# Causal masking of the exponentials by GpSimd in place of a masking product on TensorE, in a decoder layer

### What does this kernel compute?

```python
scores = jnp.einsum('bqhd,bkhd->bhqk', Q, Kp) / jnp.sqrt(jnp.float32(HD))
if causal:
    mask = jnp.tril(jnp.ones((Sq, Sk), bool))
    scores = jnp.where(mask, scores, -jnp.inf)
a = jax.nn.softmax(scores, axis=-1)
o = jnp.einsum('bhqk,bkhd->bqhd', a, V).reshape(Bq, Sq, Dm)
...
x = _layernorm(x + _attn(x, x, x, ..., True), ln1_g, ln1_b)
x = _layernorm(x + _attn(x, encoder_output, encoder_output, ..., False), ln2_g, ln2_b)
x = _layernorm(x + _moe(x, router_w, router_b, e_w1, e_b1, e_w2, e_b2), ln3_g, ln3_b)
```

### Which lines change?

The mask of the score pass is no longer added by a product. Once the exponentials of a self tile are all written, GpSimd writes zeros into the half above the diagonal of the four diagonal blocks of 128x128 in `probs`, in place, with one `affine_select`, and "weigh" waits for that in place of the last exponential. The mask of the max pass (L1004) stays. The planner is told of the GpSimd step with 1150 ns and of the shorter products, so that the order of all events is laid out anew.

```diff
             keys = S if kind else S - kt * P
-            pe = len(js) * self.pe_cols(keys) + (0 if kind else 55 * len(js))
+            pe = len(js) * self.pe_cols(keys)
             ...
             if last:
                 d["exp", n, kt] = self.a_slots[-1]
+                if kind == 0:
+                    self.order.append(("mask", n, kt))
+                    d["exp", n, kt] = self.use("pool", self.a_slots[-1] + self.HOP, 1150)
...
-                    nc.gpsimd.memset(mask_k[:, :], 0.0).then_inc(const_made, 1)
...
-                    nc.gpsimd.affine_select(out=mask_k[:, :], in_=mask_k[:, :], compare_op=ALU.is_ge, fill=NEG, base=0,
-                                            pattern=[[1, P]], channel_multiplier=-1).then_inc(const_made, 1)
...
+                elif k == "mask":
+
+                    n, kt = ev[1:]
+                    pool.wait_ge(a_free, NO.a["score", n, kt, score_groups(0, kt)[-1], True] + 1)
+                    diagonal = probs[NO.tile[n, kt] % 2][:, :, kt * P:(kt + 1) * P]
+                    nc.gpsimd.affine_select(out=diagonal, in_=diagonal, compare_op=ALU.is_ge, fill=0.0, base=0,
+                                            pattern=[[0, G], [1, P]], channel_multiplier=-1).then_inc(masked, 1)
...
                         last = nc.tensor.matmul(bank[:, i * cols:(i + 1) * cols], lhs, q_stack[kind][0:KM, G * u + j, q0:S],
-                                                start=True, stop=bool(kind))
-                        if kind == 0:
-                            last = nc.tensor.matmul(bank[:, i * cols:i * cols + P], ident_b[:, :], mask_k[:, :], start=False, stop=True)
+                                                start=True, stop=True)
                     last.then_inc(a_full, 1)
...
-                    js = score_groups(kind, kt)[-1]
-                    pe.wait_ge(a_free, NO.a["score", n, kt, js, True] + 1)
+                    if kind:
+                        pe.wait_ge(a_free, NO.a["score", n, kt, score_groups(kind, kt)[-1], True] + 1)
+                    else:
+                        pe.wait_ge(masked, NO.masks[n, kt] + 1)
```

More of the change, by code:

```diff
@@ L470, in __init__ @@
     def __init__(self):
-        self.v, self.a, self.split, self.pv, self.tile, self.ln, self.load, self.rows = {}, {}, {}, {}, {}, {}, {}, {}
+        self.v, self.a, self.split, self.pv, self.tile, self.ln, self.masks = {}, {}, {}, {}, {}, {}, {}
         v = a = 0
@@ L491, in __init__ @@
                 self.ln[ev[1:]] = len(self.ln)
+            elif k == "mask":
+                self.masks[ev[1:]] = len(self.masks)
         assert self.pv == self.tile
@@ L566, in decoder_layer @@
         stack_in = [sem(f"stack_in{s}") for s in range(SPLITS)]
+        masked = sem("masked")
         maxp_step = sem("maxp_step")
@@ L610, in decoder_layer @@
         mask_q = sba("mask_q", [P, P], BF16)
-        mask_k = sba("mask_k", [P, P], BF16)
         parts = [sba(f"parts{i}", [P, PARTS, S], BF16) for i in range(2)]
@@ L835, in attention_gpsimd @@
                     nc.gpsimd.iota(token_i[:, :], [[P, TT]], base=0, channel_multiplier=1).then_inc(const_made, 1)
-                    pool.wait_ge(const_made, 8)
+                    pool.wait_ge(const_made, 7)
                     nc.gpsimd.affine_select(out=ident[:, :], in_=ident[:, :], compare_op=ALU.not_equal, fill=1.0, base=0,
@@ L849, in attention_gpsimd @@
                 elif k == "more_constants":
-                    pool.wait_ge(const_made, 12)
+                    pool.wait_ge(const_made, 10)
                     nc.gpsimd.memset(ones_rows(k_stack[1]), ONE_PAIR).then_inc(const_made, 1)
-                    pool.wait_ge(const_made, 13)
+                    pool.wait_ge(const_made, 11)
                     nc.gpsimd.memset(v_ext[1][:, :, :, HD:HD + 1], 1.0).then_inc(const_made, 1)
@@ L991, in attention_tensor @@
                         if kind == 0 and n == 0:
-                            pe.wait_ge(const_made, 12)
+                            pe.wait_ge(const_made, 10)
                             pe.wait_ge(const_cast, 1)
@@ L1019, in attention_tensor @@
                         elif kind and b == 0 and u == 0:
-                            pe.wait_ge(const_made, 15)
+                            pe.wait_ge(const_made, 13)
                     bank = a_next(NO.a[ev])
@@ L1261, in attention_vector @@
                 elif k == "constants":
-                    dve.wait_ge(const_made, 9)
+                    dve.wait_ge(const_made, 8)
                     nc.vector.tensor_copy(ident_b[:, :], ident[:, :]).then_inc(const_cast, 1)
```

### Where does the old version spend its time?

How to read it: one execution, slowest core, us unless ns; L and a number is a source line. 1 busy time by engine, 2 the same in 40 slices (tenths; PEclk the granted TensorE clock), 3 DMA queues, 4 the chain that set the end, 5 groups by cost and what they waited for, 6 DMA issues and landing times.

```text
span 1126.3 us, 19112 instructions
## 1 busy us (share of the span) xinstructions
PE 1025.2 (91%) x6320; PEld 592.8 (53%) x6321; DVE 562.6 (50%) x922; ACT 589.4 (52%) x1200; POOL 307.2 (27%) x416
## 2 busy tenths in 40 slices
PE   2999899999999999999999999966888899999976
PEld 1644445334335534344433333311777799999965
DVE  2552467776665767766775757820331112221226
ACT  1355354676765676766566666645323343334462
POOL 5734632404104712103233032350121111111114
PEclk9999899999999999999999999988989899999988
DMA  7544132003104202104403020121112053125134
GB/s 201 148 122 112 50 103 76 20 2 105 39 1 127 72 2 57 29 2 114 159 1 85 1 81 5 37 78 50 50 47 80 15 181 122 35 105 178 51 99 139
DMA packets 71649, 83.98 MB, mean 75 GB/s; under 512 B 10656, under 2 KB 65184, under 8 KB 71456
## 3 DMA queue, kind: packets, MB, share of 16 engines
q1 hardware_dynamic: 66080, 65.79, 20.2%
q0 software_dynamic: 5504, 17.34, 4.5%
HBM read 38.89 MB, written 12.36 MB: 46 GB/s over the span
## 4 chain that ended last, share of the span: by engine, by line
PE 79%; DVE 6%; ACT 5%; issue 3%; DMA 2%; POOL 2%; SPq 2%; another core or an unknown queue 1%; ACTq 0%; POOLq 0%; DVEq 0%
PE o_bank L1041 15%; PE a_bank L1026 11%; PE v_slot L1444 11%; PE v_slot L999 9%; PE a_bank L1436 9%; PE a_bank L969 5%; ACT probs L1143 4%; PE a_bank L982 4%; PE o_bank L1436 3%; DVE max_q L1200 3%; PE v_slot L1003 3%; PE v_slot L1063 3%; PE v_slot L1049 1%; PE a_bank L951 1%; PE a_bank L1029 1%
## 5 line engine op out<-in xcount | busy, mean ns | idle before, releaser
L1200 DVE TENSOR_REDUCE max_q<-v_slot 128x1 f32<-128x1024 f32 (+3 forms) x352 | 398.5, 1171 | 144.5 <-PE v_slot L999 90.7
L1143 ACT ACTIVATE probs<-a_bank 128x512 f32<-128x512 f32 (+1 forms) x688 | 362.2, 591 | 188.4 <-PE a_bank L1026 116.2
L1026 PE MATMUL a_bank<-q_stack_cross,k_stack_cross 99*128 99x512 bf16 x512 | 166.8, 386 | 8.4 <-ACT probs L1143 6.6
L1450 ACT ACTIVATE hidden<-a_bank,b 128x128 f32<-128x128 f32 x216 | 79.2, 368 | 164.3 <-PE a_bank L1436 145.8
L999 PE MATMUL v_slot<-k_stack_cross,q_stack_cross 96*128 96x512 bf16 x512 | 151.6, 382 | 4.4 <-DVE max_q L1200 3.1
L1041 PE MATMUL o_bank<-probs,v_cross 128*32 128x512 f32 x1024 | 138.9, 615 | 13.0 <-issue 8.3
L1444 PE MATMUL v_slot<-stack_or_weights,hidden 128*128 128x256 f32 x576 | 130.9, 380 | 6.7 <-DVEq L1312 2.8
L1026 PEld LDWEIGHTS a_bank<-q_stack_cross,k_stack_cross 99*128 99x128 bf16 x512 | 46.7, 97 | 141.6 <-ACT probs L1143 91.0
L1444 PEld LDWEIGHTS v_slot<-stack_or_weights,hidden 128*128 128x128 f32 x576 | 106.5, 190 | 20.6 <-DVEq L1312 3.1
L1436 PE MATMUL a_bank<-x_col,stack_or_weights 128*128 128x128 f32 x864 | 113.1, 283 | 4.5 <-ACTq L1164 1.8
L1436 PEld LDWEIGHTS a_bank<-x_col,stack_or_weights 128*128 128x128 f32 x864 | 109.1, 199 | 7.4 <-issue 3.5
(11 more groups left out here) (236 smaller groups left out, 1154.1 us busy)
## 6 DMA issues: line engine op xcount, KB each, us to landing
stack_or_weights<-in_e_w SPq DMA_DIRECT2D x16, 1024.0 KB, 7.6
stack_or_weights<-parts SPq DMA_DIRECT2D x96, 128.0 KB, 2.4
k_stack_cross<-parts SPq DMA_DIRECT2D x96, 128.0 KB, 2.4
q_stack_cross<-parts SPq DMA_DIRECT2D x48, 128.0 KB, 2.4
inputs<-in_ctxT POOLq DMA_DIRECT2D x4, 1024.0 KB, 7.5
y_got<-token_out SPq DMA_DIRECT2D x16, 256.0 KB, 5.7
x_slots<-slots_in SPq DMA_DIRECT2D x30, 129.0 KB
inputs<-in_xT POOLq DMA_DIRECT2D x4, 512.0 KB, 5.3
```

The lines of the kernel that those rows point to most:

```text
L1026: last = nc.tensor.matmul(bank[:, i * cols:(i + 1) * cols], lhs, q_stack[kind][0:KM, G * u + j, q0:S], start=True, stop=bool(kind))
L1143: nc.scalar.activation(probs[tile % 2][:, js[0]:js[-1] + 1, q0:S], a_bank[at % AS][:, 0:len(js) * (S - q0)].rearrange("p (j t) -> p j t", ...
L1200: nc.vector.tensor_reduce(most, rows, X, ALU.max, negate=True).then_inc(v_free, 1)
L1450: nc.scalar.activation(hidden[:, f, :], h_bank[f % HB][:, 0:P], ACT.Gelu, bias=b1[:, bass.ds(e * FC + f, 1)]).then_inc(flow.gelu_done, 1)
```

### How fast was the old version?

| quantity | before |
|---|---|
| median of 3 runs | 1127.06 us (1126.14 to 1129.47) |
| profiled execution | 1128.06 us, span 1126.3 us |
| mean granted TensorE clock | 0.970 |
| TensorE matmul (PE) busy | 1025.2 us (91%) |
| ScalarE (ACT) busy | 589.4 us (52%) |
| VectorE (DVE) busy | 562.6 us (50%) |
| GpSimd (POOL) busy | 307.2 us (27%) |
| share of PE in the chain that ended last | 79% |

### What did the forecast say?

The prediction took TensorE to bound the kernel where the change acts, busy 59.47 of 60 us from 300 to 360 us. Its sum was 1127 - 15 (products) + 6 (waits) = 1118 us, range 1109 to 1128 us.

### Did it help?

The kernel now needs 1.2% more time.

The changed kernel takes 1140.16 us (median of 9 runs, 1136.61 to 1142.88) against 1126.9 us before (10 runs): a ratio of 1.0116, interval 1.0097 to 1.0135. It is slower by 13 us.

What follows compares the result with a forecast made beforehand.

Steps and rivals of the forecast that it cites:

- The masking products hold TensorE for about 15 us: Score pass on TensorE: removing 256 masking products, 0.06 us each from start to start, gives at most about 15 us.
- The masks cost some 6 us of waits: Between last exponential and weighing: GpSimd's select, 0.6 to 1.2 us, costs 0.1 us wait per tile, 6 us over 64.
- The order is laid out anew with this delay in it: Planner's order: TensorE mostly has other work during the weighing's delay of about 1 us, except around GpSimd's splits or norms.
- The way to the other side: GpSimd's splits and norms ahead of masks: some 20 us new waits outweigh 15 us, giving 1132 us; chance of slower 0.12.

### Why was the prediction wrong?

**The main cause.** The change was forecast to win 9 us and lost 13. The loss is made by the order of events that the kernel's planner lays out anew once it is told of the masks on GpSimd, and not by the masks themselves: with that order and the old masking products on TensorE, and no mask of the exponentials on GpSimd at all, the kernel took 1143.95 us against 1127.92, which is 16 us more (between 8 and 21 by the interval of the ratio) and the same as the changed kernel's 1140.16 within the spread of the runs.

**The masking products hold TensorE for about 15 us: right as a size, wrong as a gain.** The step from the start of a masking product to the start of the product behind it is 0.06 us, and 256 of them make 15. The Trainium skill, "TensorE: Matmul & The Clock Gate", Part 1, has 55.6 ns from start to start for 128 columns at the full clock, with which this trace agrees (0.06 us). But the prediction took the whole 15 us off the span, because TensorE was busy for 59.47 of 60 us. With each masking product issued twice in the old order, the kernel took 10.6 us more (1127.07 to 1137.64), so I put the worth of the products at about 10; their removal alone, in the old order and with nothing in their place, was not measured. Busy time is no proof of saturation here: in the kernel before, between 60 and 540 us, matmuls count as busy for 464.31 of 480 us, and the weight loads of the score pass waited 65.6 us for ScalarE. The Trainium skill, "Perfetto Trace Analysis", section "Identifying the Most-Contended Engine", says that the matmul busy share is no good measure of how near TensorE is to its limit. This case agrees: where matmuls were busy for 97% of the time, a third of the added 15 us of products did not show in the total.

**The masks cost some 6 us of waits: right in size, and in mechanism.** One select took 635 ns, between the 0.6 and 1.2 us that were estimated, and TensorE waited 5.1 us in all for masks, in 6 waits. These 5 us against the 10 from the products leave a gain of about 5 by estimate; with the new order held, the swap measured 4 us (1143.95 to 1140.16), inside the spread of the runs.

**"The order is laid out anew with this delay in it", and so hides it: the step that failed.** The prediction's sum, 1127 - 15 + 6, has no term for the order itself. It counted the new order as help alone and gave it no cost. It does hide the delay: with the masks of GpSimd in the old order the kernel took 1191.72 us, with 49.3 us of waits for masks, the longest 7.96 us behind four instructions of 2.34 us of a norm and the residual. But it costs 16 us elsewhere. With masking products throughout, the new order up to the end of the eighth unit and the old one behind it took 1123.83 us against 1126.31, so the early part is not where the time goes. The new order up to the 23rd unit took 1133.92, and throughout 1143.95: about half of the loss lies between the eighth and the 23rd unit and half behind it. In the middle part the waits for GpSimd's parts of the row maxima (between 180 and 540 us) are 6.4 us in place of 0.4; they cover part of the 10 us, and the rest is open. In the late part, where the last mask is long done, the changed kernel took 48.7 us from the end of the 28th unit to that of the 29th in place of 36.8: from 610 to 640 us scores stand without maxima between them (VectorE 3.25 of 30 us, before 19.60), and from 660 to 680 us maxima bunch up (VectorE 14.93 of 20 us, before 8.10), with the granted clock at 0.85 where it was 1.00. The clock is not the main part of that: with the new order and masking products it was 0.98 in these 20 us, and that unit still took 46.5 us. By the ratios, 1.29% and 0.6% above the kernel before, the old order put back behind the 23rd unit is worth 8 us, by the medians 10, so 8 to 10 of the 16 us are lost in that last part.

**The way to the other side was named with another mechanism.** The prediction had 1132 us for the case that the masks stand behind splits and norms in GpSimd. That mechanism is real in the old order, where such waits are 49.3 us. In the changed kernel they are 5.1 us, and the time came out at 1140 us for a cause that the prediction did not consider. The range of 1109 to 1128 us left no room for what the new order itself costs.

**What stays open.** The plan gives 1150 ns to a select that takes 635. With 700 in its place the same instructions took 1131.89 us, 8 us less than with 1150, but still 5.6 us more than the 1126.31 of the kernel before. I did not find out whether an order exists in which the masks on GpSimd win, nor how much of the bad order comes from the shorter products and how much from the delay in the plan, nor what the middle part of the new order loses beside its waits for the maxima. The estimated sum in an order that fits, 10 us won and 5 given back, says that there is little to be had.

### What carries over to other kernels?

Where a program lays out the instructions from estimated durations, a change of one estimate is a second change of its own: run the new order with the old instructions, and the old order with the new ones, before giving the time to either. Price work that leaves TensorE by doing it twice rather than by the busy share of its matmuls. And look for stretches in which two engines that should work side by side take turns; the Trainium skill, "Perfetto Trace Analysis", section "Optimization Strategy", says that interleaving such regimes can help, and here the order that kept them interleaved behind the 23rd unit was 8 to 10 us shorter.

### What was not expected of the hardware?

- The select in place over four blocks of 128x128 f32 took 635 ns, little more than twice the 296 ns of one block of 128x128 bf16, and near the 611 ns of a cast of 128x512 elements.
- Where the order let TensorE wait often, its granted clock was mostly lower too: with the masks of GpSimd in the old order it was 0.80 on average from 60 to 180 us, between its two levels of 1.2 and 2.4 GHz, where the kernel before had 1.00 and 0.94 in the two halves of that stretch. In the changed kernel it was 0.85 from 660 to 680 us, in a row of waits of about 0.5 us for VectorE; but the new order with masking products had the same row of waits and 0.98 there, so the waits alone do not settle it.
